# Root store behind the next duo's sums, with mean square and product two and four steps later, in the first query tile

**Profile.** How to read it: one execution, slowest core, us unless ns; L and a number is a source line. 1 busy time by engine, 2 the same in 40 slices (tenths; PEclk the granted TensorE clock), 3 DMA queues, 4 the chain that set the end, 5 groups by cost and what they waited for, 6 DMA issues and landing times.

```text
span 2452.4 us, 36819 instructions; the slowest of 8 cores (2426.2 to 2452.4 us)
## 1 busy us (share of the span) xinstructions
PE 1911.1 (78%) x10793; PEld 647.4 (26%) x10952; DVE 1454.9 (59%) x2533; ACT 1375.5 (56%) x1519; POOL 574.8 (23%) x546
## 2 busy tenths in 40 slices
PE   2557896975568776889899789988988999496968
PEld 1123331211111121333223223332332333142423
DVE  3343786455536566666653766656365666668882
ACT  2233566876667655777777578776766777000100
POOL 3132562333333321112211112212111131300000
PEclk8778995556655576999989899998999999697979
DMA  9849886566677852333235323232542322251203
GB/s 195 168 71 225 269 275 208 183 203 211 193 224 226 217 158 58 88 103 89 56 104 154 92 71 106 89 71 70 150 115 69 98 86 63 48 184 39 77 1 112
DMA packets 174751, 319.95 MB, mean 130 GB/s; under 512 B 52380, under 2 KB 89500, under 8 KB 166112
## 3 DMA queue, kind: packets, MB, share of 16 engines
q0 software_dynamic: 55344, 190.86, 27.8%
q1 hardware_dynamic: 119216, 126.73, 19.1%
HBM read 301.77 MB, written 43.01 MB: 141 GB/s over the span
## 4 chain that ended last, share of the span: by engine, by line
PE 39%; DMA 19%; DVE 17%; issue 12%; ACT 5%; POOL 4%; SPq 2%; DVEq 1%; ACTq 0%; POOLq 0%
PE pm L860 7%; PE pv L860 6%; PE pv L837 5%; PE pb L824 4%; PE pz L840 3%; DMA wfp<-wd 3%; PE pm L874 3%; PE pv L874 2%; DMA zt<-zscr 2%; ACT eB L1027 2%; DMA wmb<-wmod 2%; PE pv L749 2%; DMA zscr<-zs 2%; DMA qd<-qo 1%; POOL ua L641 1%
## 5 line engine op out<-in xcount | busy, mean ns | idle before, releaser
L1025 ACT ACTIVATE eA<-pb,mneg 128x1024 bf16<-128x1024 f32 x512 | 572.3, 1118 | 453.6 <-PE pb L824 452.8
L1027 ACT ACTIVATE eB<-pb,mneg 128x1024 bf16<-128x1024 f32 x512 | 569.3, 1112 | 0.0
L837 PE MATMUL pv<-eA,vv 128*64 128x512 bf16 x1024 | 383.5, 463 | 105.6 <-POOL sqn L648 90.4
L824 PE MATMUL pb<-qq,kk 32*128 32x512 bf16 x2048 | 320.2, 441 | 97.4 <-ACT eB L1027 77.5
L838 PE MATMUL pv<-eB,vv 128*64 128x512 bf16 x1024 | 384.1, 463 | 0.0
L860 PE MATMUL pv<-xqt,wob 128*128 128x512 bf16 x985 | 246.8, 384 | 33.1 <-DVE xqt L1370 24.6
L860 PE MATMUL pm<-xqt,wob 128*128 128x512 bf16 x985 | 242.3, 379 | 16.4 <-DVE prod L1394 6.7
L840 PE MATMUL pz<-eA,c_o 128*32 128x512 bf16 x1024 | 234.1, 451 | 0.0
L840 PE MATMUL pz<-eB,c_o 128*32 128x512 bf16 x1024 | 233.9, 450 | 0.0
L641 POOL TENSOR_TENSOR ua<-Ww,rAB 64x512 f32<-64x512 f32 x64 | 111.1, 1736 | 520.5 <-DMA rAB<-rscr 518.0
L1046 ACT ACTIVATE th<-gs 128x512 f32<-128x512 f32 x128 | 80.9, 632 | 258.2 <-DVE gs L1383 258.0
(11 more groups left out here) (213 smaller groups left out, 2701.6 us busy)
## 6 DMA issues: line engine op xcount, KB each, us to landing
wfp<-wd POOLq DMA_DIRECT2D x32, 1024.0 KB, 7.7
xt<-wg POOLq DMA_DIRECT2D x16, 1024.0 KB, 11.3
xt<-wu POOLq DMA_DIRECT2D x16, 1024.0 KB, 7.2
kk<-kd SPq DMA_DIRECT2D x128, 128.0 KB, 3.1
wfp<-wg POOLq DMA_DIRECT2D x16, 1024.0 KB, 7.1
vv<-vd SPq DMA_DIRECT2D x64, 256.0 KB, 3.7
rAB<-rscr SPq DMA_DIRECT2D x64, 256.0 KB, 4.2
wfp<-wu POOLq DMA_DIRECT2D x16, 1024.0 KB, 8.4
```

Source lines behind the costliest of these rows:

```text
L824: ins = t.matmul(b[:, 512 * h:512 * (h + 1)], k[r:r + 32, ks], q[r:r + 32, :], start=True, stop=True, tile_position=(r, 0))
L837: t.matmul(pv0[0:64, :], va, a[:, hs], start=first, stop=last, tile_position=(0, 0))
L1025: s_.activation(eA[s % 2][:], pb0[:], AF.Exp, scale=float(SCAL), bias=mneg[:, 2 * p:2 * p + 1]).then_inc(sm("exp_a"), 1)
L1027: s_.activation(eB[s % 2][:], pb1[:], AF.Exp, scale=float(SCAL), bias=mneg[:, 2 * p + 1:2 * p + 2]).then_inc(sm("exp_b"), 1)
```

**Old kernel.**

| | us |
|---|---|
| median of 3 runs | 2452.08 (2443.2 to 2453.61) |
| profiled execution, slowest core | 2453.54 |
| its span in the profile | 2452.4 (cores 2426.2 to 2452.4) |
| granted TensorE clock, by core | 0.837 to 0.851 of full |
| TensorE busy | 1911.1 (78%) |
| VectorE busy | 1454.9 (59%) |
| ScalarE busy | 1375.5 (56%) |
| GpSimd busy | 574.8 (23%) |

**Computes.**

```python
h = _layernorm(x, axis=-1) * (1 + ca) + sa
# differential attention: 16 pairs of heads, head size 32, 2048 tokens
probs = softmax(einsum('bhqd,bhkd->bhqk', q, k))
w = probs[:, :, 0] - lam * probs[:, :, 1]
attn = einsum('bhqk,bhkd->bhqd', w, v)
rms = rsqrt(mean(attn * attn, axis=-1) + EPS)
attn = attn * rms * subln_g * (1.0 - LAMBDA_INIT)
x = x + ga * (attn @ Wo)
h = _layernorm(x, axis=-1) * (1 + cb) + sb
# feed-forward: both products with weights rounded to -1, 0, 1 and inputs rounded to 8 bits
x = x + gb * bitlinear(silu(bitlinear(h, w_gate)) * bitlinear(h, w_up), w_down)
```

**Change tried.** For the 8 duos of the first tile (`wide`), the mean-square product moves from step e + 12 to e + 14. The store and load of the mean square and the inverse root follow it by the same distances as before (1, 2 and 4 steps), so the root now stands at e + 18 on VectorE. SyncE stores the root at e + 18, in its program behind the load of the next duo's sums, and spreads it at e + 20 (before: e + 16 and e + 17). VectorE's product `attend` moves from e + 20 to e + 24. In the schedule of the first tile's output product, the first step moves from 150 to 154.

```diff
+wide = lambda dd: dd < 8
@@ _schedule
         if kind == "MS":
-            return duo_end(f) + 12
+            return duo_end(f) + (14 if wide(f) else 12)
...
         if kind == "O":
+            first = 128 * (f + 1) + (26 if wide(8 * f + 7) else 22)
             if key[2] or not f:
-                return 128 * (f + 1) + 22 + key[2]
+                return first + key[2]
             rounded = after(("SC", f - 1), 13)
-            return rounded and max(128 * (f + 1) + 22, rounded)
+            return rounded and max(first, rounded)
@@ sp_program
+        def y_store(dd):
+            y.wait_ge(sm("y_set"), dd + 1)
+            y.dma_start(bass.AP(dr["yscr"], 4096 * (dd % 2), [[8, 128], [1, 8]]), yt[:]).then_inc(sm("y_stored"), 16)
+
+        def y_spread(dd):
+            y.wait_ge(sm("y_stored"), 16 * (dd + 1))
+            if dd:
+                y.wait_ge(sm("attn_set"), dd)
+            for pl in range(2):
+                y.dma_start(rb[64 * pl:64 * (pl + 1), :],
+                            bass.AP(dr["yscr"], 4096 * (dd % 2) + 512 * pl, [[0, 64], [1, 512]])).then_inc(sm("rb_in"), 16)
@@ hop
-                elif s == ms + 4:
-                    y.wait_ge(sm("y_set"), dd + 1)
-                    y.dma_start(bass.AP(dr["yscr"], 4096 * i, [[8, 128], [1, 8]]), yt[:]).then_inc(sm("y_stored"), 16)
-                elif s == ms + 5:
-                    y.wait_ge(sm("y_stored"), 16 * (dd + 1))
-                    if dd:
-                        y.wait_ge(sm("attn_set"), dd)
-                    for pl in range(2):
...
+                elif s == ms + 4 and not wide(dd):
+                    y_store(dd)
+                elif s == ms + 5 and not wide(dd):
+                    y_spread(dd)
+
+            for dd in range(max(0, s // 16 - 4), min(32, s // 16)):
+                if s == duo_end(dd) + 18 and wide(dd):
+                    y_store(dd)
+                elif s == duo_end(dd) + 20 and wide(dd):
+                    y_spread(dd)
@@ norm_steps
-                elif s == ms + 8:
+                elif s == (duo_end(dd) + 24 if wide(dd) else ms + 8):
                     attend(dd)
```

More of the change, by code:

```diff
@@ L506, in hop @@
                     y.dma_start(mt[:], bass.AP(dr["mscr"], 4096 * i, [[8, 128], [1, 8]])).then_inc(sm("mt_in"), 16)
-                elif s == ms + 4:
-                    y.wait_ge(sm("y_set"), dd + 1)
-                    y.dma_start(bass.AP(dr["yscr"], 4096 * i, [[8, 128], [1, 8]]), yt[:]).then_inc(sm("y_stored"), 16)
-                elif s == ms + 5:
-                    y.wait_ge(sm("y_stored"), 16 * (dd + 1))
-                    if dd:
-                        y.wait_ge(sm("attn_set"), dd)
-                    for pl in range(2):
-                        y.dma_start(rb[64 * pl:64 * (pl + 1), :],
-                                    bass.AP(dr["yscr"], 4096 * i + 512 * pl, [[0, 64], [1, 512]])).then_inc(sm("rb_in"), 16)
+                elif s == ms + 4 and not wide(dd):
[7 more added lines that the diff above has]
+                    y_spread(dd)
         def tile_moves(f, s):
```

**Estimate beforehand.** The prediction took a ring through TensorE, the sums and the inverse root to bound the first tile. About 15 us, a few us more and perhaps 5 us made about 20 us off 2452 us: 2432 us, range 2398 to 2458 us.

**After the run.** Slower: a run takes 1.3% more time than it did.

The kernel after is slower: the ratio to the kernel before is 1.0133, with a 95% interval of 1.0091 to 1.0176. Its two undisturbed runs took 2482.82 and 2483.69 us against a median of 2452.68 us before; two more runs, with one die at a lower clock, lift its plain median to 2513.66 us and are left out of the ratio.

The account below looks back on a forecast made before the run.

Parts of the forecast that it names:

- the ring: First tile: TensorE waits for the square, that for the reciprocals, these for sums stored after the previous duo's inverse root; 78.9 us waited.
- the step that failed: First tile: VectorE's waits for the spread root (36.6 us) and sums (30.8 us) shorten, weights asked for earlier; a few us gained.
- The load of the mean square and the root leave the ring, 6 us a duo: First tile: the mean square's load (2.67 us) and root (about 3.4 us) leave the ring; seven duos would give 42 us.
- Most of it comes back as the piece of step 13, leaving 2 us a duo: First tile: the mean square's copy waits behind weight piece 13, leaving 2 us a duo, about 15 us over the tile.
- The other side: First tile: mean square behind piece 13 and spread beside the reciprocals' loads lengthen the ring 3 us a duo; 2475 us; slower 0.10.
- The later output product: 5 us gained, nothing lost: End of first tile: output product starts four steps later, gaps in the feed-forward's stream absorb them; perhaps 5 us gained.

**Why the prediction was wrong.**

It forecast 2432 us, with 2398 to 2458 us as the range, and gave slower a chance of 0.10. The kernel became 1.33% slower.

**The main cause.** The mean-square product was moved from 12 to 14 steps behind a duo's end, and with it VectorE's copy of its result, which so came to stand behind the weight piece of step 13. The load of that piece is asked for by GpSimd only when it is through with the square. The copy then waits for a megabyte to land and for the piece to be worked off: it started 10.6 us behind the square instead of 3.8 us. SyncE waits for the copy's store before it sends the next duo's sums, so the wait goes round the ring. With the copy alone put ahead of the piece the ratio fell from 1.0133 to 1.0021 (0.9997 to 1.0045), and with the product back at 12 steps to 1.0006 (0.9986 to 1.0027). This is what one line takes back. The forecast had counted it, though; what it had not counted is told under the step that failed, and it is why the kernel with the copy ahead is level with before and not faster.

**TensorE is held by a ring.** Right. Its waits for the square from 440 to 870 us went from 78.9 to 86.1 us in the profiled core while its busy time hardly moved (310.2 to 313.3 us), and the first tile became 24 us longer, mean of 8 cores.

**The load of the mean square and the root leave the ring, 6 us a duo.** Right, and mis-sized on the low side: with the order on SyncE changed, the stretch from the landed mean-square store to the request for the next sums' store fell from 11.7 to 4.0 us. The duo read had one of the quicker loads of the mean square (2.67 us); its mean over the duos and cores before was 4.2 us, and 3.5 us from there to the root's store.

**Most of it comes back as the piece of step 13, leaving 2 us a duo.** Right for these two terms: the copy lost 6.8 us behind the square and the store gained 1.5 us, so with the 7.7 us the two come to -2.4 us.

**The step that failed: everything else in a duo stays as it is or gets shorter.** The sum held only gains beyond these terms: VectorE's waits for the spread root and the sums would shrink, and weights would be asked for earlier. The wait for the root did vanish in the profiled core, but the weights were asked for later, and a term of 6.5 us was missing: GpSimd started the normalization 15.7 us behind the sums instead of 10.4, and took 1.2 us longer over it. -2.4 and +6.5, with -0.6 at the end of the turn, are the +3.5 us a duo that were measured, against the -2 us forecast. With the copy alone put ahead of the piece the square still ended 6.8 us later than before, and a duo took 51.4 us, as before (51.3): this term eats what the new order on SyncE gives. No run put GpSimd's start back to where it was. In the kernel before, the root was spread and the product made 2.4 us ahead of the next sums (48.9 us of 51.3); with the store behind those sums the product came 12.3 us after them, in front of the normalization that overwrites its input. Three things then wanted the same microseconds. The spread went out just ahead of the load of the reciprocals. The root's wait for the mean square, 32.5 us in the profiled core, held the weight piece behind it, so that in the second to fourth duo a weight load went out within 1.4 us of the sums instead of 4 to 10 us ahead of them. And the product waited for the spread. The medians of the cores for the landing of the reciprocals went from between 4.3 and 5.8 us to between 7.2 and 9.2 us.

The timelines tell which of them came last in front of GpSimd. In the kernel after it was the reciprocals in 28 of the 56 turns, whose landing had moved from 9.2 to 13.5 us behind the sums, and a weight load that GpSimd has to issue first in the other 28, which had moved from 9.5 to 13.3 us. The product never was the last. It came to the front only when the others were eased: with the copy ahead of its piece, the spread behind the load of the reciprocals and the root behind the next weight piece, the reciprocals landed in 4.9 to 6.8 us again, yet GpSimd started no sooner (16.4 us), since in 50 of 56 duos it now waited for the product. How the 5.3 us divide among the three isn't settled: whichever was eased, another held GpSimd until 14.1 us or later.

The Trainium skill ("DMA: Bandwidth & Descriptors", section "Issuing engines are not separate DMA queues") says that transfers started by SyncE and by GpSimd run on the same 16 engines and interleave. The landing times fit that: SyncE's load took 7.2 to 9.2 us with its own spread ahead of it and GpSimd's weight load in flight, and 4.9 to 6.8 us with both moved away.

**The other side was named, and priced too low in chance.** The sentence for a slower outcome had the mean square behind the piece and the spread beside the reciprocals, 3 us a duo, 2475 us. The size is about what happened (3.5 us a duo, 2483 us), and the copy behind the piece was part of it, but the spread was the smaller part of the rest: cut to one row of 64 in each half, it gave back only about 1 us a duo. The later weight load was not named. The forecast treated as unlikely what its own rows gave no reason to leave out: nothing had been subtracted for a spread of 256 KB that was to go out right in front of a load on the ring.

**The later output product: 5 us gained, nothing lost.** Wrong in sign, small in size. From pair 16 to pair 19 the kernel after was 15 us quicker (81.8 against 97.0 us), as the output product and TensorE's wait in front of it (mean of 8 cores 12.6 us before, 9.1 us after) now came behind the copy of pair 19; from pair 19 to pair 24 it gave back 20 us (156.6 against 136.2). The stream had no gap for the four steps: TensorE's wait for VectorE's largest magnitude of the second norm (the traces show it as `th`), which follows the output product, grew from 5.3 to 5.5 us to 14.9 to 16.8 us over the cores. With that step alone changed in the kernel before, the wait grew the same way (15.6 to 16.4 us), the wait in front of the output product was gone, and the whole took 1.0014 (0.9978 to 1.0051). The 4 us more behind pair 24 stay unexplained.

**What to carry to other kernels.**

Moving a wait in an in-order program isn't only taking it out of one place: list what stands between the old and the new position on every engine, and check what each of those instructions waits for, here a megabyte that another engine asks for only at the end of the same stage. When a ring is shortened by putting work behind its next turn, follow that work to its last reader; if a buffer of the next turn is freed by it, as `ua` is by the product, it is still in the ring and shows as soon as the other waits are taken away. If a wait comes back under another line with about the same total, the ring hasn't changed, and the number to compare is the time of one turn.

**What the runs showed of the hardware.**

The same GpSimd instruction, a 64x512 product, took 1.26 us while VectorE stood idle or reduced, and mostly 2.1 to 3.2 us while VectorE was comparing or rounding weights. VectorE paid as well: the rounding took 3.16 us instead of 2.35. An example from core 2 of the run with the mean square's copy ahead of the weight piece and the root's spread behind the load of the reciprocals, first VectorE, then GpSimd in the same stretch:

```profile
560.25 2.35 DVE L1144 SCALAR_TENSOR_TENSOR wqn<-wfp,nhcol,wgt 128x2048 fp8e4<-128x2048 f32 x1
...
566.26 1.91 DVE L1139 TENSOR_SCALAR wgt<-wfp,hcol 128x2048 bf16<-128x2048 f32 x1 [2.99 <-DMA wfp<-wu]
568.27 3.16 DVE L1144 SCALAR_TENSOR_TENSOR wqn<-wfp,nhcol,wgt 128x2048 fp8e4<-128x2048 f32 x1
```

```profile
565.82 1.26 POOL L656 TENSOR_TENSOR ub<-Ww,rAB 64x512 f32<-64x512 f32 x1
567.15 2.13 POOL L655 TENSOR_TENSOR ua<-Ww,rAB 64x512 f32<-64x512 f32 x1
569.34 3.21 POOL L656 TENSOR_TENSOR ub<-Ww,rAB 64x512 f32<-64x512 f32 x1
```

The first product began while VectorE waited for weights, the second met the end of the comparison (`wgt`), the third lay over the rounding (`wqn`). The Trainium skill ("SBUF — State Buffer", section "SBUF: two separate sides") tells of one pair of ports that the two engines share, held by one instruction at a time while the other blocks. The trace fits that: the third product ended 1.1 us behind the rounding, close to the 1.26 us that it takes alone. Both sides lose when they meet, 0.8 us and 1.9 us here. It is one reason why a normalization that starts later, beside weight pieces, also lasts longer: 10.8 us against 9.6. In both kernels every normalization that met no comparison or rounding took 7.9 us, and those of the kernel after that did meet them took 9.6 to 13.9 us.
